# Two row loops of a five-engine kernel, each placed at the head of a fetch block, closing branch still hinted

## The chip, the cores and the metric

One core of one Trainium2 chip. The metric is the device time of one execution in microseconds (us); of the kernel before there are three runs.

## What is computed

Two layers over x, of shape (1, 128 rows, 256 tokens, 256 channels), float32. Cut to what matters:

```python
x = x + L0(_gn(x))      # 8 heads of 32, full attention within each row
x = x + L1(_gn(x))      # 4 heads of 64, keys within 16 tokens of the query

def _gn(v): # group norm, 32 groups, statistics over all rows and tokens
def L0(x):
    x = layernorm(x); q, k, v = x @ qkv_w.T; gate = sigmoid(x @ gate_w.T + gate_b)
    w = softmax(q k^T + x2d @ x2d_w.T * factor)
    return ((v w) * gate) @ final_w.T + final_b
def L1(x):
    q, k, v = x @ w_in.T + b_in
    w = softmax(where(|i - j| <= 16, q k^T / 8, -inf))
    return (w v) @ w_out.T + b_out
```

## The kernel before

The kernel is written engine by engine. Each of the five engines (TensorE, VectorE, ScalarE, GpSimd and SyncE, in the profile PE, DVE, ACT, POOL and SP) has its own instruction stream, and the streams meet only in semaphores. Each stream has the same plan: a start (constants; statistics of x over 32 chunks of 1024 tokens; the bias of layer 0), then layer 0 over the 128 rows, then the group norm of what layer 0 wrote, then layer 1 over the 128 rows.

One row is one unit of work of 256 tokens. Work on neighbouring rows overlaps: `body0(m)` and `body1(m)` of an engine issue what that engine does for row m, for the row before it (`last`) and for the next two (`nxt`, `far`). On TensorE, `body0` issues projections (`project`, L453, and `project_tokens`, L462), scores (L480), transposes of the probabilities (`turns`, L493), the product with v (`mixes`, L505) and transposes of the normalised tokens (L552). VectorE subtracts the bias and takes the row minimum (`mins`, L868), copies transposed probabilities (`turn_copy`, L879), forms inverses (L874), splits values into two parts (L845, L899, L905, L920) and adds the residual (L856). GpSimd normalises probabilities (L354).

All ten row loops (five engines, two layers) come from one helper, `over_rows`, which unrolls four rows:

```python
for m in range(-before, UNROLL):
    body(Row(None, m))
with eng.bass.Fori(0, ROWS // UNROLL - 2, engines=[eng.engine], hint_back_edge=True) as i:
    for k in range(UNROLL):
        body(Row(i, UNROLL + k))
for m in range(ROWS - UNROLL, ROWS + after):
    body(Row(None, m))
```

So rows 4 to 123 run in a loop of 30 passes of four rows, and the rows ahead and behind are straight code. The loop runs on its own engine alone, with no barrier between engines. Its body begins with a BRANCH_PREFETCH_HINT for the closing branch (`hint_back_edge`) and ends with an add to the counter and a COMPARE_BRANCH back to the body's first instruction; all of these have line L96. In the built program the body of layer 0 has 385 instructions on VectorE, 129 on GpSimd and 42 on SyncE; on TensorE it has 640 matmuls, each with a weight load of its own, and 112 others. Over the start's chunks runs another helper, `over_chunks` (L107), whose loops have neither hint nor placement.

Of the kernel before, what the change touches and what calls it, by code (L numbers as in the profile page):

```python
# [29 lines left out]
ROWS, TOK, CH = 128, 256, 256  # L30
# [22 lines left out]
UNROLL = 4  # L53
# [38 lines left out]
def over_rows(eng, before, after, body):  # L92

    for m in range(-before, UNROLL):
        body(Row(None, m))
    with eng.bass.Fori(0, ROWS // UNROLL - 2, engines=[eng.engine], hint_back_edge=True) as i:  # L96
        for k in range(UNROLL):
            body(Row(i, UNROLL + k))
    for m in range(ROWS - UNROLL, ROWS + after):
        body(Row(None, m))  # L100
# [11 lines left out]
def conv_preact_kernel(nc, xT, x_nat, pairT, w0_d, wf0_d, pair_w, vec0, w1_d, wf1_d, vec1, bv1, ident_d, group_d, band_d, x1T, outT):  # L112
# [5 lines left out]
    with ExitStack() as ctx:  # L118
# [167 lines left out]
        def _(sp):  # L286
# [18 lines left out]
            def rows(n, of, to):  # L305
                def body(m):
                    if (m + -1).exists:

                        wait(sp, y_done[n], m.times(CB))
                        apart(sp, sp_passed)  # L310
                        sp.dma_start(to[:, :, (m + -1).tokens()], y_sb[:, (m.base - 1) % 2]
                                     ).then_inc(y_out[n][(m.base - 1) % 2], 16)
                    if (m + 3).exists and (m.loop is not None or m.base + 3 < ROWS):
                        slot = (m.base + 3) % XSLOTS
                        sp.dma_start(x_sb[:, slot], of[:, :, (m + 3).tokens()]).then_inc(x_in[n][slot], 16)
                        if n == 0:

                            wait(sp, g_done[0], (m + 3).times(1, -1))
                            apart(sp, sp_passed)
                            sp.dma_start(x_tok[:, (m.base + 3) % 2], x_tok_v[:, bass.ds((m + 3).times(TB), TB), :]  # L320
                                         ).then_inc(x_tok_in[(m.base + 3) % 2], 16)

                over_rows(sp, 3, 1, body)
                for s in range(2):
                    sp.wait_ge(y_out[n][s], 16 * ROWS // 2)
# [6 lines left out]
        def _(pool):  # L332
# [13 lines left out]
            def body0(m):  # L346
# [31 lines left out]
                if nxt.exists:  # L378
                    norms(nxt, 0)

            over_rows(pool, 2, 0, body0)

            pool.wait_ge(turn_ps[0][1], PAIRS0 * ROWS)
# [3 lines left out]
            def body1(m):  # L387
                for s in range(HP):
# [11 lines left out]
                    if r.exists:  # L400
                        wait(pool, inv_done[1], r.times(HP, g + 1))
                        apart(pool, pool_passed)
                        for a in range(2):
                            for ib in range(TB):
                                w = prob1[:, r.base % 2, g, a, ib, ib * (TOK - WIN):ib * (TOK - WIN) + WIN]
                                pool.tensor_scalar(w, w, row_inv1[:, r.base % 2, g, a, ib:ib + 1], 1.0,  # L406
                                                   ALU.mult, ALU.mult).then_inc(norm_done[1], 1)

            over_rows(pool, 2, 0, body1)

# [665 lines left out]
```

## Time and profile before

| | us |
|---|---|
| median of 3 runs | 3883.28 |
| lowest, highest | 3879.12, 3885.64 |
| profiled execution | 3882.37 |
| its span, first to last instruction | 3880.5 |
| TensorE busy | 3584.0 (92%) |
| VectorE busy | 3097.5 (80%) |
| ScalarE busy | 2583.5 (67%) |
| GpSimd busy | 1994.2 (51%) |

How to read it: times are from the span's start. TensorE has two rows of its own, PE for the matmuls and PEld for the weight loads, which overlap them. "Idle before" is the time an engine stood still ahead of a group, and the name behind the arrow is what ended it; "issue" means that the profile shows nothing that it waited for. [...]

### The profile page before, as it was taken

The page shows a single profiled execution, that of the slowest core. Times are in us where ns is not written, and L with a number is a line of the kernel's source. Part 1 is how long each engine was busy: PE and PEld are TensorE (multiplying, and loading weights), DVE is VectorE, ACT ScalarE, POOL GpSimd, SP SyncE. Part 2 cuts the span into 40 slices and gives each one's busy share as a digit, 9 for nine tenths or more (in the row PEclk, how much of TensorE's full clock was granted, in tenths as well). Part 3 has the DMA queues.
Part 4 walks back from the last instruction along what each step waited for, and adds up shares of the span by engine and source line. Part 5 has one row for each costly group of instructions (what it writes and reads, how often), then busy time and mean ns, then how long its engine had stood idle before and what let it go on. Part 6 is the DMA issues. An engine that isn't in the chain of part 4 may idle for free.

```text
span 3880.5 us, 120998 instructions
## 1 busy us (share of the span) xinstructions
PE 3584.0 (92%) x36234; PEld 3025.6 (78%) x36234; DVE 3097.5 (80%) x11357; ACT 2583.5 (67%) x8615; POOL 1994.2 (51%) x3722
## 2 busy tenths in 40 slices
PE   4579999999999999999999997999999999999998
PEld 1167778778877787878877876888888888888887
DVE  4479999999999999999999996666667676666666
ACT  1158888888888888888888884555555555555554
POOL 0056666666666666666766663333333333333333
PEclk7589999999999999999999998999999999999999
DMA  9911111111111111111111110111111111111111
GB/s 366 350 44 50 48 42 49 49 49 42 47 49 49 46 43 49 49 49 41 49 49 49 45 44 31 44 43 49 43 49 43 49 43 49 43 49 45 47 47 41
DMA packets 189031, 238.40 MB, mean 61 GB/s; under 512 B 11824, under 2 KB 176176, under 8 KB 184752
## 3 DMA queue, kind: packets, MB, share of 16 engines
q1 hardware_dynamic: 184368, 204.17, 16.6%
q10 hardware_dynamic: 4608, 33.56, 2.3%
q8 instruction: 28, 0.46, 0.1%
q14 instruction: 27, 0.22, 0.0%
HBM read 170.57 MB, written 67.11 MB: 61 GB/s over the span
## 4 chain that ended last, share of the span: by engine, by line
PE 48%; DVE 18%; issue 13%; POOL 10%; ACT 5%; DMA 3%; DVEq 1%; ACTq 0%; POOLq 0%; SPq 0%
PE work L453 22%; PE work L462 5%; POOL prob L354 5%; PE turn L493 5%; PE turn L601 5%; PE mix L614 5%; ACT prob L686 4%; PE score L480 3%; DMA x_chunk<-xT 3%; PE score L584 3%; DVE att L999 2%; DVE kT L920 2%; POOL g_tok L368 2%; POOL g_tok L365 2%; DVE att L905 2%
## 5 line engine op out<-in xcount | busy, mean ns | idle before, releaser
L354 POOL TENSOR_SCALAR prob<-prob,row_inv 128x256 f32<-128x256 f32 x2048 | 1049.2, 530 | 681.0 <-DVE row_inv L874 668.4
L453 PE MATMUL work<-src,w 128*128 128x256 f32 x7680 | 1075.8, 289 | 40.1 <-DVE y_sb L856 29.9
L453 PEld LDWEIGHTS work<-src,w 128*128 128x128 f32 x7680 | 946.6, 189 | 161.8 <-issue 84.5
L686 ACT ACTIVATE prob<-prob,row_min 128x256 f32<-128x256 f32 x2048 | 1022.9, 504 | 38.9 <-DVE row_min L868 38.9
L868 DVE CUSTOM_DVE_ANT_0 prob<-score,neg_bias 128x256 f32<-128x256 f32 x2048 | 752.9, 419 | 112.2 <-PE score L480 101.5
L406 POOL TENSOR_SCALAR prob<-prob,row_inv 128x160 f32<-128x160 f32 x1024 | 387.8, 397 | 668.6 <-DVE row_inv L992 668.6
L748 ACT ACTIVATE prob<-prob,row_min 128x160 f32<-128x160 f32 x1024 | 426.5, 418 | 437.8 <-DVE row_min L971 437.8
L493 PE MATMUL turn<-ident,prob 128*128 128x128 f32 x4096 | 626.3, 275 | 35.4 <-DVE probT L879 29.9
L692 ACT COPY probT<-turn 128x512 f32<-128x512 f32 x512 | 299.4, 585 | 349.5 <-PE turn L493 349.5
L493 PEld LDWEIGHTS turn<-ident,prob 128*128 128x128 f32 x4096 | 462.7, 141 | 78.5 <-POOL prob L354 47.8
L453 PE MATMUL work<-att,wf 128*128 128x256 f32 x3072 | 433.4, 291 | 19.1 <-DVE att L999 2.3
L462 PE MATMUL work<-w,src 128*128 128x256 f32 x3072 | 422.8, 287 | 1.2 <-issue 1.2
L453 PEld LDWEIGHTS work<-att,wf 128*128 128x128 f32 x3072 | 383.5, 191 | 39.7 <-DVE att L999 37.0
L462 PEld LDWEIGHTS work<-w,src 128*128 128x128 f32 x3072 | 374.2, 188 | 29.8 <-issue 29.6
L686 ACT ACTIVATION_READ_ACCUMULATOR prob<-prob,row_min 128x1 f32 x2048 | 392.3, 192 | 0.0
L879 DVE COPY probT<-turn 128x512 f32<-128x512 f32 x512 | 350.3, 684 | 25.2 <-PE turn L493 9.3
L971 DVE CUSTOM_DVE_ANT_0 prob<-score,band 128x160 f32<-128x160 f32 x1024 | 269.7, 320 | 68.5 <-PE score L584 68.5
L601 PE MATMUL turn<-ident,prob 128*128 128x128 f32 x2048 | 307.7, 273 | 1.5 <-issue 1.5
L480 PE MATMUL score<-kT,nqT 32*128 32x256 f32 x6144 | 251.7, 294 | 56.6 <-DVE kT L920 54.2
L1004 DVE COPY probT<-turn 128x320 f32<-128x320 f32 x256 | 124.5, 486 | 215.2 <-PE turn L601 215.2
L480 PEld LDWEIGHTS score<-kT,nqT 32*128 32x128 f32 x6144 | 200.3, 184 | 109.3 <-issue 109.3
L395 POOL TENSOR_SCALAR g_tok<-x_sb,gn_scale,gn_shift 128x256 f32<-128x256 f32 x256 | 139.0, 550 | 271.0 <-DMA x_sb<-x1T 270.6
(86 smaller groups left out, 5316.1 us busy)
## 6 DMA issues: line engine op xcount, KB each, us to landing
pair_chunk<-pairT ACTq DMA_DIRECT2D x32, 1024.0 KB, 7.5
x_chunk<-xT SPq DMA_DIRECT2D x32, 1024.0 KB, 8.0
x_sb<-xT SPq DMA_DIRECT2D x128, 256.0 KB, 3.4
x_tok<-x_nat SPq DMA_DIRECT2D x128, 256.0 KB, 3.4
x1T<-y_sb SPq DMA_DIRECT2D x128, 256.0 KB, 2.2
x_sb<-x1T SPq DMA_DIRECT2D x128, 256.0 KB, 2.9
outT<-y_sb SPq DMA_DIRECT2D x128, 256.0 KB, 2.2
prob<-w_d SPq DMA_DIRECT2D x1, 1024.0 KB, 8.4
```

Of the source, the lines that this page charges most:

```text
L354: pool.tensor_scalar(prob[:, h, ib], prob[:, h, ib], row_inv[:, h, ib:ib + 1], 1.0, ALU.mult, ALU.mult).then_inc(norm_done[0], 1)
L406: pool.tensor_scalar(w, w, row_inv1[:, r.base % 2, g, a, ib:ib + 1], 1.0, ALU.mult, ALU.mult).then_inc(norm_done[1], 1)
L453: ins = pe.matmul(out[:, cb], w[:, of_w, kb, cols + cb * P:cols + (cb + 1) * P], x[:, of_x, kb], start=n == 0, stop=n == len(terms) - 1)
L462: ins = pe.matmul(out[:, tb], x[:, of_x, kb, tb * P:(tb + 1) * P], w[:, of_w, kb, cols:cols + CH], start=n == 0, stop=n == len(terms) - 1)
L480: ins = pe.matmul(score[:, h, ib], nqT[q, r.base % 2, of_q, hg, ib * P:(ib + 1) * P], kT[q, r.base % 2, of_k, hg], start=n == 0, stop=n == ...
L493: ins = pe.transpose(turn[:, jb * TOK + ib * P:jb * TOK + (ib + 1) * P], prob[:, h, ib, jb * P:(jb + 1) * P], ident[:])
L601: ins = pe.transpose(turn[:, n * P:(n + 1) * P], prob1[:, m.base % 2, g, a, ib, jb * P:(jb + 1) * P], ident[:])
L686: act.activation(prob[:, h, ib], prob[:, h, ib], ACT.Exp, bias=row_min[:, h, ib:ib + 1], scale=-1.0, accum_out=row_sum[:, h, ib:ib + 1]).t ...
L692: act.copy(probT[:, h // HPG, h % HPG].rearrange("p b t -> p (b t)"), turn[:]).then_inc(turn_done[0][0], 1)
L748: act.activation(w, w, ACT.Exp, bias=row_min1[:, nxt.base % 2, s, a, ib:ib + 1], scale=-1.0, accum_out=row_sum1[:, nxt.base % 2, s, a, ib: ...
L868: dve.tensor_tensor_reduce(prob[:, h, ib], score[:, h % HPG, ib], neg_bias[:, ib, h], 1.0, 3.0e38, ALU.add, ALU.min, row_min[:, h, ib:ib + ...
L879: dve.tensor_copy(probT[:, h // HPG, h % HPG].rearrange("p b t -> p (b t)"), turn[:]).then_inc(turn_done[0][1], 1)
```

## The change

```diff
-    with eng.bass.Fori(0, ROWS // UNROLL - 2, engines=[eng.engine], hint_back_edge=True) as i:
+    with eng.bass.Fori(0, ROWS // UNROLL - 2, engines=[eng.engine], hint_back_edge=True, head_slot={eng.engine: 0}) as i:
```

On VectorE, at the entry of the loop of layer 0 (the last rows of straight code, then the loop; "ISA" is the mark, and the hint is the body's first instruction):

```order
 L845 TENSOR_TENSOR src<-xnT,src 128x512
 L879 COPY probT<-turn 128x512
+L96 ISA
 L96 UNCONDITIONAL_BRANCH
 L96 BRANCH_PREFETCH_HINT
```

One mark is added; nothing else on this engine changes place.

On TensorE, at the entry of the loop of layer 1:

```order
 L584 MATMUL score<-kT,nqT 128x160 x12
 L453 MATMUL work<-src,w 128x256 x12
+L96 ISA
 L96 UNCONDITIONAL_BRANCH
 L96 BRANCH_PREFETCH_HINT
```

Again one mark, and the order of all matmuls stays. The other engines and the other layer show the same.

## Rows read from the trace of the kernel before

**Rows 1.** The page, busy us, share of the span and instructions by engine.
```profile
PE 3584.0 (92%) x36234; PEld 3025.6 (78%) x36234; DVE 3097.5 (80%) x11357; ACT 2583.5 (67%) x8615; POOL 1994.2 (51%) x3722
```

**Rows 2.** Busy time by stage: stage, its length, then each engine's.
```profile
core 0: us, PE busy (x) PEld busy (x) DVE busy (x) ACT busy (x) POOL busy (x), PEclk, DMA share, GB/s
...
367.00:2314.00 1947.00, 1841.04 (x20396) 1554.73 (x20389) 1789.87 (x6611) 1599.40 (x5099) 1323.89 (x2203) 1.00 0.16 47
...
2512.00:3828.00 1316.00, 1302.49 (x12035) 1144.93 (x12035) 910.58 (x3470) 714.20 (x2661) 476.16 (x1158) 1.00 0.15 46
```

**Rows 3.** Line L96, all instructions; durations in ns, least/median/most.
```profile
L96 PEldq BRANCH_PREFETCH_HINT  x60: 31/31/50, 297.8 to 3783.4; - x60
...
L96 DVEq BRANCH_PREFETCH_HINT  x60: 39/39/61, 299.3 to 3785.1; - x60
...
L96 POOLq COMPARE_BRANCH  x60: 44/49/65, 365.0 to 3827.1; - x60
...
L96 PEldq COMPARE_BRANCH  x60: 88/223/249, 365.4 to 3828.6; - x60
...
L96 DVEq COMPARE_BRANCH  x60: 55/61/84, 366.4 to 3830.3; - x60
```

**Rows 4.** Waits from 367 to 2314 us: us in total, times, longest.
```profile
DVE prob L868 <- issue: 5.6, 28, 0.2
```

**Rows 5.** Timeline of weight loads at the heads of four rows.
```profile
533.94 0.78 PEld L480 LDWEIGHTS score<-kT,nqT 32*128 32x128 f32 x24 [0.17 <-issue]
...
550.72 0.78 PEld L480 LDWEIGHTS score<-kT,nqT 32*128 32x128 f32 x24 [0.17 <-issue]
...
567.59 0.78 PEld L480 LDWEIGHTS score<-kT,nqT 32*128 32x128 f32 x24 [0.25 <-issue]
...
584.28 0.77 PEld L480 LDWEIGHTS score<-kT,nqT 32*128 32x128 f32 x24 [0.17 <-issue]
```

**Rows 6.** The page, DMA queues of the whole run: packets, MB, share.
```profile
q8 instruction: 28, 0.46, 0.1%
q14 instruction: 27, 0.22, 0.0%
```

**Rows 7.** DMA queues from 299 to 367 us, the first pass of layer 0.
```profile
q8 instruction: 6, 0.10, 0.6%
q14 instruction: 5, 0.04, 0.2%
```

**Rows 8.** DMA queues from 367 to 2314 us, then from 2512 to 3828 us.
```profile
## 3 DMA queue, kind: packets, MB, share of 16 engines
q1 hardware_dynamic: 94238, 90.85, 15.5%
issues: line engine op xcount, KB each, median us to landing
...
q1 hardware_dynamic: 62612, 60.36, 14.7%
```

**Rows 9.** Timeline of weight loads, layer 0: heads of the first four passes.
```profile
298.31 0.77 PEld L480 LDWEIGHTS score<-kT,nqT 32*128 32x128 f32 x24 [0.17 <-issue]
...
366.17 0.78 PEld L480 LDWEIGHTS score<-kT,nqT 32*128 32x128 f32 x24 [0.36 <-issue]
...
433.24 0.78 PEld L480 LDWEIGHTS score<-kT,nqT 32*128 32x128 f32 x24 [0.26 <-issue]
...
500.40 0.78 PEld L480 LDWEIGHTS score<-kT,nqT 32*128 32x128 f32 x24 [0.25 <-issue]
```

**Rows 10.** Layer 1: weight loads at three pass heads; queues from 2464 to 2512.
```profile
2465.82 0.46 PEld L601 LDWEIGHTS turn<-ident,prob 128*128 128x128 f32 x4
...
2511.31 0.46 PEld L601 LDWEIGHTS turn<-ident,prob 128*128 128x128 f32 x4
...
2556.79 0.46 PEld L601 LDWEIGHTS turn<-ident,prob 128*128 128x128 f32 x4
...
q8 instruction: 2, 0.03, 0.3%
q14 instruction: 1, 0.01, 0.1%
```

**Rows 11.** GpSimd's timeline behind layer 0's loop; DMA queues from 2360.5 to 2363.
```profile
2359.93 0.94 POOL L354 TENSOR_SCALAR prob<-prob,row_inv 128x256 f32<-128x256 f32 x2 [1.03 <-DVE row_inv L874]
2362.51 0.93 POOL L354 TENSOR_SCALAR prob<-prob,row_inv 128x256 f32<-128x256 f32 x2 [1.64 <-issue]
...
q14 instruction: 1, 0.01, 1.2%
```

## The prediction

> **What bounds the kernel now.** I read four things: who is busy, what a loop's closing branch costs today, whether instructions are fetched while the loops run, and what a wait for a fetch costs.
>
> Who is busy: the page gives TensorE 92%, VectorE 80%, GpSimd 51% of the span [rows 1]. By stage, TensorE works 1841.04 of 1947 us in the stretch that the loop of layer 0 fills and 1302.49 of 1316 us in that of layer 1 [rows 2]. So TensorE sets the pace, VectorE (1789.87 of 1947 us) stands close behind in layer 0, and what is to matter must make one of these two late or early, in nearly every pass. The two loops together take some 3,300 us, 60 passes; the straight code before, between and behind them takes the rest.
>
> What the edge costs: on its sequencer, each engine has 60 hints and 60 closing branches, at 31 to 39 ns a hint and 44 to 61 ns a branch, 223 ns on TensorE [rows 3]. What of this reaches the work? In layer 0, VectorE stands idle 0.20 us behind the edge with nothing to wait for, "issue", 28 times and 5.6 us in all; TensorE's weight loads show 0.25 us of idle where they show 0.17 us at the head of a row inside the pass [rows 4, 5]. The rows start at 533.94, 550.72, 567.59 and 584.28 us: the row that ends in the edge takes 16.87 us, the next 16.69, the one before 16.78 [rows 5]. What is lost at the edge is made up in the row behind it.
>
> Whether instructions are fetched: the page has two queues of kind "instruction", with 28 and 27 packets in the whole run [rows 6]. 11 of them lie in the first pass of layer 0 (6 and 5) [rows 7]. From 367 to 2314 us, 29 passes, and from 2512 to 3828 us, 29 passes of the other loop, there is none: the data queue is the only one listed [rows 8]. So today every engine keeps its whole body, wherever its head lies, and no back edge waits for a fetch. The first pass of layer 0 takes 366.17 - 298.31 = 67.86 us, the second and third 67.07 and 67.16 us [rows 9]: streaming the body in for the first time costs about 0.7 us, once. In layer 1 two passes take 45.49 and 45.48 us, the first of them while 3 packets still land [rows 10].
>
> What a fetch costs where it isn't hidden: GpSimd finishes at 2360.87 us and starts again at 2362.51 with no releaser, 1.64 us, and the one packet of that window is an instruction packet [rows 11]. That is the nearest row to a jump to code that is not there.
>
> **The change part by part.** It touches the entry of two loops on five engines; each gets one alignment mark before the entry branch, and nothing in the body. Hint, body and closing branch are the same instructions in the same order.
>
> (1) The 58 steady passes. There is no fetch to remove, so the gain is 0. Cover: none is needed, since the work hidden does not exist. The lower bound is that the idle behind the edge on VectorE in layer 0 vanishes with a better placed head, -5.6 us [rows 4]; I take 0, since the closing branch is still taken and its target still has to be started from. The upper bound is a new miss, see the second rival; 0 is nearest to the rows, which show none in 58 passes with heads at ten unplaced addresses.
>
> [...]
>
> (3) First passes. The body is still streamed once; 0.7 us stays [rows 9], at best it goes: -0.7.
>
> (4) Straight code behind the loops. All of it moves against the block boundaries. The one wait for a fetch on GpSimd [rows 11] may go, move to where it is hidden, or be joined by another: -1.6 to +1.6 us, and I take 0.
>
> Sum: 0 + 0.6 + 0 + 0 = +0.6 us on the profiled execution's 3882.37 us, 3883.0; the median of the three runs lies 0.9 us above that execution, so 3883.9, say 3884. Bounds of the sum without a steady effect: 0 - 0.7 - 1.6 = -2.3 and 6.6 + 1.6 = +8.2 us.
>
> [...]
>
> **The rivals.**
>
> *Fetches at the back edge that the placement removes (faster).* A body that straddles one block more than is held would be refetched in each pass. Price: up to 1.64 us [rows 11] in each of layer 0's 30 passes, 49 us, so 3835 us. For it: nothing in the trace, unless fetches pass unrecorded. Against it: no packet in the loops [rows 8], and an edge row only 0.08 us longer than its neighbour [rows 5]. Chance 0.05. [...]
>
> *A body that the placement makes one block too long (slower).* At the head of a block, VectorE's 385 instructions end with the closing branch as number 385. The packets of the second queue are half as big as those of the first (0.22 MB in 27 against 0.46 MB in 28 [rows 6]); if the larger ones are whole blocks of 256 places, the smaller ones hold 128. 385 is 3 x 128 + 1, so the branch alone would stand in a fourth piece. If reaching it calls up the next piece, and that takes the place of the head, each back edge waits for a fetch that the hint, one body earlier, does not prevent. It lies on VectorE, close to the bound in layer 0. Price: up to 1.64 us x 30, 49 us, so 3932 us; from 7.8/30 = 0.26 us per pass it decides the sign. Against it: unplaced, the same body also touches four such pieces at any offset, and it shows no refetch [rows 8]. Chance 0.06.
>
> *Entries that miss.* As in (2) with its upper price: 3883.3 + 3.3 to 8.2, about 3888 us. For it: a head moved by over 128 places lies two of the small pieces further. Against it: happens only twice. Chance 0.15, of which 0.03 is over the bound for slower.
>
> *The edge gets cheaper.* The 5.6 us of VectorE's idle go, 3878 us. Chance 0.03.
>
> *The mark does nothing,* since the loader leaves the heads where they are: 3883.3 us. The time alone would not tell this from my forecast. Chance 0.08.
>
> **How the numbers follow.** My forecast, no steady effect and a cheap entry, has the remaining 0.63, at 3884 us. A measurement of this kernel tells apart 0.2%, 7.8 us. Faster by more than that is only the first rival, 0.05. Slower are the second and the costly end of the third, 0.06 + 0.03 = 0.09. The rest is 0.86. The range runs from 3878 (the edge gets cheaper; also -2.3 us and 3 us of the spread of the runs shown, 3879.12 to 3885.64) to 3891 (the upper bound of the sum, +8.2, on 3883.3, less half a microsecond). Left out are the two rivals with a refetch and the tail of the third, about 0.13.
>
> **What would show it.** In the profile of the changed kernel: the instruction queues empty again in both loops, with about 28 and 27 packets plus two or three; passes of 67.2 and 45.5 us on TensorE; closing branches as long as before; a start of the first pass in layer 0 that is later by under 2 us against the work before it. The forecast is wrong if instruction packets turn up inside the loops, if a pass changes by over 0.13 us, or if the stretch between the loops changes by over 5 us.

## The result, and the profile after

The changed kernel takes 3897.18 us (median of 8 runs, 3893.21 to 3900.44) against 3882.59 us (8 runs, 3879.12 to 3893.81); the ratio, estimated over all runs, is 1.0032, 95% interval 1.0021 to 1.0043, so 12.4 us slower, from 8 to 17 (the medians alone lie 14.6 us apart). The forecast was no change, 3884 us, 3878 to 3891. It was wrong: a loss of over 0.2% had 9% of the chances.

The page of the changed kernel, its first lines and the two instruction queues:

```profile
span 3896.0 us, 121008 instructions
...
PE 3583.6 (92%) x36234; PEld 3024.1 (78%) x36234; DVE 3096.9 (79%) x11357; ACT 2583.2 (66%) x8615; POOL 1994.5 (51%) x3722
...
q8 instruction: 30, 0.49, 0.1%
q14 instruction: 34, 0.28, 0.0%
```

The work is the same to the microsecond [rows 1]. Ten more instructions (the loader's jumps, one per loop) and nine more packets of code, 2 large and 7 small ones [rows 6]. That the queues of kind "instruction" carry code, and the one with the large packets TensorE's, shows in the experiments below: with TensorE alone placed they have 30 and 27 packets, with the other four placed 28 and 34. The queues of kind "hardware_dynamic" carry the data: q1 and q10 of the kernel before move 204.17 and 33.56 MB, and its page gives 170.57 MB read from HBM and 67.11 MB written. So the time lies in waits. Where? The wait behind the edge in the 29 later passes of layer 0, as in [rows 4], and the queues of the 29 later passes of each loop, as in [rows 8]:

```profile
DVE prob L868 <- issue: 5.4, 28, 0.2
```

```profile
q1 hardware_dynamic: 94403, 90.99, 15.9%
issues: line engine op xcount, KB each, median us to landing
...
q1 hardware_dynamic: 62603, 60.34, 15.0%
issues: line engine op xcount, KB each, median us to landing
```

No packet of code in the passes, and the same idle behind the edge. The heads of the first three passes of layer 0 in the weight loads' timeline, as in [rows 9], with the last group ahead of the loop (more groups lie between the second line and the third):

```profile
302.68 0.45 PEld L493 LDWEIGHTS turn<-ident,prob 128*128 128x128 f32 x4
308.82 1.36 PEld L480 LDWEIGHTS score<-kT,nqT 32*128 32x128 f32 x24 [5.70 <-issue]
...
378.32 0.79 PEld L480 LDWEIGHTS score<-kT,nqT 32*128 32x128 f32 x24 [0.30 <-issue]
...
445.50 0.78 PEld L480 LDWEIGHTS score<-kT,nqT 32*128 32x128 f32 x24 [0.25 <-issue]
```

The second pass takes 67.18 us, as before. But TensorE stands idle for 5.70 us where it enters the loop, 0.17 before, with nothing to wait for that the profile shows. (The figure in brackets is the gap, 308.82 less 302.68 + 0.45, but for rounding.) The rows with a q behind the engine's name are its sequencer's: PEldq has at L96 the 60 hints at 31 ns, register instructions (60 times FUSED_REGOPS at 50 ns and ALU_OP at 32 ns) and the branches. These name the instruction:

```profile
L96 POOLq COMPARE_BRANCH  x62: 38/49/65, 302.3 to 3845.8; - x62
L96 PEldq COMPARE_BRANCH  x62: 80/223/5526, 302.8 to 3847.3; - x62
```

There are 62 branches instead of 60 [rows 3], on each of the five engines, the two new ones being the loader's jumps over the unused places. The one at layer 0's entry lasts 5526 ns, the one at layer 1's 1133 ns. A second stall stands behind the loop of layer 0, which ends at 2326.05 us:

```profile
2326.62 0.30 PEld L480 LDWEIGHTS score<-kT,nqT 32*128 32x128 f32 x8 [0.17 <-issue]
2330.85 0.93 PEld L480 LDWEIGHTS score<-kT,nqT 32*128 32x128 f32 x16 [3.92 <-issue]
```

In the kernel before, the same group of 24 runs through behind the exit:

```profile
2314.54 0.78 PEld L480 LDWEIGHTS score<-kT,nqT 32*128 32x128 f32 x24 [0.17 <-issue]
```

In the changed kernel it breaks after eight. By stage, from TensorE's own sequencer (the MOVE that sets the counter, and the first and last closing branch of each loop), in us:

| stage | before | after | difference |
|---|---|---|---|
| start, to layer 0's loop | 297.73 | 302.73 | +5.00 |
| entry and first pass, layer 0 | 67.66 | 74.88 | +7.22 |
| 29 passes, layer 0 | 1948.56 | 1948.44 | -0.12 |
| exit of layer 0 to the entry of layer 1 | 149.86 | 154.20 | +4.34 |
| entry and first pass, layer 1 | 45.59 | 47.84 | +2.25 |
| 29 passes, layer 1 | 1319.21 | 1319.19 | -0.02 |
| the rest | 51.90 | 48.71 | -3.19 |

The start cannot be read as the change's: in the profiles of the experiments below it lies between 295.75 and 304.52 us with no relation to what was placed (304.52 where only layer 1 was). The rest moves between 48.7 and 51.9 us likewise. The two ends of layer 0's loop, 7.2 and 4.3 us, are what has to be explained. The stage behind the exit differs between profiles too: over all the runs of this document it takes 148.1 to 152.9 us where TensorE does not stall at the exit and 154.0 to 157.3 where it does. So the stall is certain, and its size is to be read from the weight loads and the times. The 2.25 us at layer 1's entry do not show in the time: the run that places layer 0 alone loses as much, within the intervals.

The stall at the entry is 5.7 us and the stage 7.2 us longer. The lowered clock accounts for the difference, by an estimate: 5.2 us at a mean of 0.64 do the work of 3.3 us at the full clock, 1.9 us lost. Busy time by stretch, with the granted clock (third number from the right), at the entry, behind it, and behind the stall at the exit:

```profile
302.80:308.80 6.00, 0.57 (x6) 0.33 (x4) 1.66 (x4) 1.48 (x6) 5.12 (x9) 0.74 0.39 108
308.80:314.00 5.20, 5.17 (x52) 3.72 (x53) 2.26 (x10) 2.35 (x8) 1.06 (x1) 0.64 0.01 3
314.00:330.00 16.00, 15.00 (x171) 12.55 (x170) 14.67 (x57) 12.49 (x41) 8.64 (x17) 1.00 0.18 50
...
2330.80:2337.00 6.20, 6.15 (x48) 4.33 (x48) 3.41 (x16) 2.55 (x9) 1.56 (x2) 0.53 0.01 3
```

After each idle stretch TensorE runs for some microseconds at a granted clock of 0.50: in slices of 0.5 us it reads 0.50 from 306.0 to 312.5 us and 0.99 to 1.00 behind that, and 0.50 again from 2330.0 to 2336.5 us (0.64 and 0.53 are means over the stretch). The 24 weight loads take 1.36 us at the entry instead of 0.78. In the kernel before, the granted clock is 1.00 all through both ends of the loop.

### The profile page after: what moved, and what is told of

Read it like the earlier page. It is cut to its first block, busy times and chain, and to the rows that moved or that the text cites. A ratio compares the mean times of both kernels' runs of the same rounds, so it can differ in the third digit from the quotient of the medians.

```text
span 3896.0 us, 121008 instructions
## 1 busy us (share of the span) xinstructions
PE 3583.6 (92%) x36234; PEld 3024.1 (78%) x36234; DVE 3096.9 (79%) x11357; ACT 2583.2 (66%) x8615; POOL 1994.5 (51%) x3722
## 3 DMA queue, kind: packets, MB, share of 16 engines
q1 hardware_dynamic: 184368, 204.17, 16.9%
q10 hardware_dynamic: 4608, 33.56, 2.3%
HBM read 170.57 MB, written 67.11 MB: 61 GB/s over the span
## 4 chain that ended last, share of the span: by engine, by line
PE 47%; DVE 18%; issue 14%; POOL 10%; ACT 5%; DMA 4%; DVEq 1%; ACTq 0%; POOLq 0%; SPq 0%
PE work L453 22%; POOL prob L354 6%; PE work L462 5%; PE turn L493 5%; PE turn L601 5%; PE mix L614 5%; ACT prob L686 4%; PE score L480 3%; DMA x_chunk<-xT 3%; PE score L584 3%; POOL g_tok L368 2%; POOL g_tok L365 2%; DVE att L999 2%; DVE kT L920 2%; DVE att L905 2%
```

## The experiments

Each differs from the changed kernel in which loops are placed where; `at` stands for the argument `head_slot`, and `layer` is handed to `over_rows`. Ratios are to the kernel before on the same chip.

**Which layer.**

```diff
+    at = {eng.engine: 0} if layer == 0 else None
```

> Placed heads in layer 0's loops only. Theory (entry and exit fetches): the lost time sits at the two ends of layer 0's loop on TensorE, 5.5 us at its entry (the loader's jump waits for a block that is only just asked for) and some 3.9 us right behind its exit (the body ends 16 places short of a block's end, and the next block is not there). So +8 to +11 us against the kernel before, with the TensorE entry branch at 5.5 us again and layer 1's entry as in the kernel before. Rival A (the start stage became slower by its layout): 5 us more before the first row loop, and little else. Rival B (the passes themselves got slower): passes above 67.2 us.

Measured: ratio 1.0032, 1.0020 to 1.0044, 12.4 us: the whole loss. First pass of layer 0 75.47 us, stage behind the exit 157.31, 29 passes 1949.73 us (1948.44 in the changed kernel, and up to 1949.69 in runs that lose nothing), start 295.75: rivals A and B are out. The other layer alone (`layer == 1`):

> Placed heads in layer 1's loops only. Theory: VectorE, ScalarE, GpSimd and SyncE wait 3.2 to 3.6 us each at layer 1's entry, side by side, and TensorE about 1 us; +2 to +4 us in all, the first pass of layer 1 absorbing part. Layer 0's entry and exit as in the kernel before. Rival A: 5 us in the start stage here too. Rival B: passes of layer 1 above 45.5 us.

Measured: ratio 0.9999, 0.9990 to 1.0008, no difference that can be told. The expectation was off in a telling way: of four engines only VectorE waited 3 us (2.98 from MOVE to hint); ScalarE, GpSimd and SyncE needed 0.52 to 0.56, TensorE 0.48. Without the padding in layer 0 their code lies elsewhere, so that the same mark asks for a jump of another length. That the price hangs on how far the jump goes fits this, but how far each one went was not measured.

**Which engine.**

```diff
+    at = {eng.engine: 0} if eng.engine == mybir.EngineType.PE else None
```

> TensorE's two loops placed, the other engines' not. Theory: nearly all of layer 0's loss is TensorE's own (5.5 us entry, 3.9 us exit), layer 1 gives 0 to 1 us: +8 to +11 us. Rival C (the waits of the engines add up, one after the other): only +5 us or less here, and the rest in the run that places the other four.

Measured: ratio 1.0027, 1.0016 to 1.0037, 10.5 us. The long branch is there again:

```profile
L97 PEldq COMPARE_BRANCH  x62: 80/223/5026, 304.5 to 3848.9; - x62
```

The complement, `None` for TensorE and place 0 for the others:

> The other four engines' loops placed, TensorE's not. Theory: in layer 0 ScalarE and SyncE wait 4.4 to 4.6 us at their entry (their jump passes over a whole piece of code), VectorE and GpSimd do not; TensorE is held by ScalarE for 1 to 4 us. In layer 1 all four wait about 3.3 us, worth 2 to 3 us. Together +3 to +7 us, less than the sum with the run that places TensorE alone would ask for, since the waits lie side by side. Rival C: +8 us or more.

Measured: ratio 1.0001, 0.9992 to 1.0010, no difference where 3 to 7 us were expected. The entry waits are there (ScalarE 4.78, SyncE 5.01 us from MOVE to hint in layer 0; 2.8 to 3.4 us on all four in layer 1), and the first pass of layer 0 takes 69.96 us instead of 67.66, but of this at most 4 us can be in the time. Rival C is out: the loss is TensorE's.

**Entry and exit apart.** TensorE's body of layer 0 has 1520 instructions, 16 short of six blocks of 256: in the trace a pass has 704 matmuls, 704 weight loads and 112 others. (The description of the kernel gives 640 matmuls; the 64 of L505 run as 128, and by 640 the sum would come out wrong.) At place 0 the closing branch leaves 16 places up to the block's end. Place 64 changes both ends:

```diff
+    at = {eng.engine: 64} if eng.engine == mybir.EngineType.PE and layer == 0 else None
```

> Only TensorE's loop of layer 0 is placed, at place 64 of a block instead of 0. Theory: unplaced, that head lies some 3 to 25 places into a block, so place 64 is in the same block and the jump finds its code: entry branch to hint under 0.5 us instead of 5.2 to 5.7. The body's 1520 instructions then end 48 places into a seventh block, so the code behind the exit is there: no 3.9 us of idle. No more than 1 us slower than the kernel before, against the 10.5 us of the run that places TensorE at 0. Rival D (any placement jump costs its 5 us): +5 us or more. Rival E (the exit's stall comes from the longer program, not from where the body ends): mid stage again 154 us or more, against 149.9.

Measured: ratio 1.0001, 0.9992 to 1.0010. The entry branch and the exit's group of weight loads:

```profile
L97 PEldq COMPARE_BRANCH  x61: 80/223/299, 299.4 to 3827.6; - x61
...
2315.70 0.78 PEld L481 LDWEIGHTS score<-kT,nqT 32*128 32x128 f32 x24 [0.17 <-issue]
```

No branch of TensorE lasts over 299 ns, from MOVE to hint it takes 0.46 us, the exit's group runs through, and the stage behind it is 148.38 us. One mark and one jump, as before, but a shorter jump and no loss: D and E are out. Then the entry alone:

```diff
+    at = {eng.engine: 64} if eng.engine == mybir.EngineType.PE and layer == 0 else None
...
+    if at:
+        eng.addr_align(256, offset=0, max_nops=0)
```

> As the run with place 64, but with a second mark ahead of it that first sends TensorE to the next block's place 0: the entry misses, the exit does not. Theory: entry 5.2 to 5.7 us again, first pass some 74 us, mid stage as with place 64; +5 to +7 us in all. Rival: if the exit's stall is a late echo of the entry's, it comes back here, +10 us.

Measured: ratio 1.0011, 1.0002 to 1.0020, 4.3 us (1 to 8), where 5 to 7 were expected. The stall now stands ahead of the MOVE, so the stage table would put it into the start; the weight loads show it:

```profile
296.23 0.45 PEld L496 LDWEIGHTS turn<-ident,prob 128*128 128x128 f32 x4
302.91 1.37 PEld L483 LDWEIGHTS score<-kT,nqT 32*128 32x128 f32 x24 [6.22 <-issue]
```

There is no stall at the exit, where the group of 24 takes 0.78 us. And the exit alone, by one mark in TensorE's stream far ahead, where it is idle:

```diff
             pe.wait_ge(weights_set, sum(len(scales) for _, _, scales in weights))
+            pe.addr_align(256, offset=223, max_nops=0)
```

> No loop is placed; one mark in TensorE's code ahead of the first rows, where TensorE stands idle for 10 us, shifts all behind it so that layer 0's head falls on place 4 with no jump at the entry. The body then ends 12 places short of a block's end. Theory: entry 0.1 us as before, first pass under 69 us, but some 4 us of idle in the weight loads right behind the exit; +4 to +6 us. Rival D: 0 us, since there is no jump at the loop.

Measured: ratio 1.0014, 1.0005 to 1.0023, 5.4 us (2 to 9), with no jump at any loop. The first pass is 67.89 us, the stage behind the exit 154.02, and the stall is there:

```profile
2318.88 0.30 PEld L482 LDWEIGHTS score<-kT,nqT 32*128 32x128 f32 x6 [0.17 <-issue]
2322.83 1.14 PEld L482 LDWEIGHTS score<-kT,nqT 32*128 32x128 f32 x18 [3.66 <-issue]
```

It breaks after 6 weight loads; with the head at place 0 it broke after 8. Two weight loads with their matmuls are four instructions, and the head is four places further on: the stall is a block's boundary (0 + 1520 + 16 and 4 + 1520 + 12 both come to 1536, six times 256). 4.3 + 5.4 = 9.7 us, against 10.5 us (6 to 14) for TensorE placed at 0. The same arithmetic bounds the unplaced head: it lies at place 16 or later, since the kernel before has no stall at its exit, and before place 64, which the jump reached without a wait.

**A placement without loss.**

```diff
+NEAR = {mybir.EngineType.PE: (64, 144), mybir.EngineType.DVE: (0, 96), mybir.EngineType.Activation: (80, 176), mybir.EngineType.Pool: (208, 0), mybir.EngineType.SP: (130, 224)}
...
+    at = {eng.engine: NEAR[eng.engine][layer]}
```

> All ten loops placed, hint kept, but each at a place that its jump reaches inside the block it already stands in or the piece behind it: TensorE 64 and 144 (layer 0, layer 1), VectorE 0 and 96, ScalarE 80 and 176, GpSimd 208 and 0, SyncE 130 and 224. Theory: no entry waits over 1 us on any engine, and TensorE's body of layer 0 ends past a block's boundary, so no stall at the exit: within 2 us of the kernel before. Rival D (the placement itself costs, wherever it lands): +8 us or more, as with place 0.

Measured: ratio 0.9999, 0.9990 to 1.0008. All ten loops are placed, with 62 branches on each engine:

```profile
L98 PEldq COMPARE_BRANCH  x62: 80/218/238, 298.5 to 3833.3; - x62
```

The longest is 238 ns, and no engine takes over 0.65 us from MOVE to hint. What costs is the place, 0 on TensorE, not placing.

**What the hint does.** The prediction took the absence of packets in the passes to mean that the bodies simply stay. The kernel before without the hint:

```diff
-    with eng.bass.Fori(0, ROWS // UNROLL - 2, engines=[eng.engine], hint_back_edge=True) as i:
+    with eng.bass.Fori(0, ROWS // UNROLL - 2, engines=[eng.engine], hint_back_edge=False) as i:
```

> The kernel before without the hint of the closing branch, nothing placed. Theory: the hint is why the block behind the body is not fetched while the loop runs and why the head stays loaded; without it VectorE (385 instructions, four pieces of 128) runs on into the next piece and finds its head gone at each back edge: instruction packets in every pass and 3 us or more per pass of layer 0, +90 us or more. Rival F: the bodies stay loaded in any case and the hint is only an instruction: same passes, 67.2 us, time within 6 us of the kernel before, no packets in the loops.

Measured: 4013.27 us, ratio 1.0330, 1.0314 to 1.0345, 128 us slower. Its queues from 400 to 2250 us, and VectorE's timeline at one back edge:

```profile
q1 hardware_dynamic: 84048, 81.02, 14.5%
q14 instruction: 129, 1.06, 0.2%
```

```profile
659.08 0.18 DVE L875 RECIPROCAL row_inv<-row_sum 128x4 f32<-128x4 f32 x1 [2.96 <-issue]
...
661.34 0.42 DVE L869 CUSTOM_DVE_ANT_0 prob<-score,neg_bias 128x256 f32<-128x256 f32 x1 [1.10 <-issue]
```

Five small packets per pass, a pass of 71.70 us instead of 67.17 (medians), and 4.5 us x 29 = 131 us. VectorE stands idle for 2.96 and 1.10 us there with nothing to wait for. Rival F is out; the queue with the large packets has none from 400 to 2250 us, and it is TensorE's (30 instead of 28 when TensorE alone is placed), so TensorE's body stays. Then place 0 everywhere without the hint:

> All loops at place 0 as in the changed kernel, but without the hint. Theory: placement does not stand in for the hint. VectorE's 385 instructions touch four pieces of 128 at any offset, so it still loses its head at each pass: about 4.4 us a pass of layer 0, +125 us or more, with instruction packets in every pass. Rival (what counts is the number of blocks of 256, three unplaced and two placed): no packets in the passes and at most +15 us.

Measured: ratio 1.0013, 1.0003 to 1.0023, 5 us. TensorE's branches, and the queues from 400 to 2250 us:

```profile
L97 PEldq COMPARE_BRANCH  x62: 76/208/5214, 302.6 to 3844.7; - x62
...
q1 hardware_dynamic: 89760, 86.53, 15.6%
```

No packets in the passes. The theory was wrong and its rival's number right: place 0 does stand in for the hint on VectorE. TensorE's entry stalls as before, but its exit does not (the stage behind it is 149.39 us), at the very place where the hinted loop stalls. The large packets tell why. Here the queue takes one more at 368.0 us, as the first pass ends, and the next only behind the exit. In the changed kernel the last packet begins at 357.2 us and the next at 2328.6, 2.6 us after the last closing branch. So without the hint the block behind the body is there in time, and with it that block comes only after the exit. This is the view of 367.9 to 368.9 us without the hint, then of 2328 to 2329.6 us in the changed kernel:

```profile
q8 instruction: 1, 0.02, 6.3%
...
q8 instruction: 1, 0.02, 3.8%
```

Why does place 0 help VectorE? Either two blocks of 256 stay loaded (a body of 385 touches two from place 0 and three from any place past 127), or four pieces of 128 stay and the fifth is asked for only once the fourth is under way, which at place 0 never comes, since instruction 385, the closing branch, is the first of the fourth. Both are the author's suppositions; the 128 is an estimate, half of 256 as the small packets are half of the large ones (1.06 MB in 129 against 0.46 MB in 28, 8.2 and 16.4 KB each). Place 100 tells them apart. From there the body still touches two blocks and four pieces, as from place 0, but it goes 101 instructions into the fourth piece:

```diff
+    at = {eng.engine: 100 if eng.engine == mybir.EngineType.DVE and layer == 0 else 0}
```

> As the run with all loops at place 0 and no hints, but VectorE's loop of layer 0 at place 100: 100 + 385 = 485, still two blocks of 256. Theory G (four pieces of 128 stay; the fifth is asked for once the fourth is under way, which at place 0 never happens since the closing branch is the fourth's first instruction): the fourth piece is now entered with 101 instructions to go, so refetches in each pass, 71.7 us, +125 us or more. Theory H (what stays is two blocks of 256): no packets in the passes, 67.2 us, about +5 us as at place 0.

Measured: 3976.78 us, ratio 1.0239, 1.0224 to 1.0255, and from 400 to 2250 us

```profile
q1 hardware_dynamic: 85680, 82.60, 14.7%
q14 instruction: 131, 1.07, 0.2%
```

The refetch is back in every pass, five packets of 8 KB each time: theory H is out, and G fits, though its size was put too high (93 us over the kernel before, where 125 or more were expected). Whether exactly four pieces are held was tried with no other length of body. Last, no hints and only VectorE's loop of layer 0 at place 0:

> No hints; the only placed loop is VectorE's of layer 0, at place 0. Theory: of all ten loops only that one lost its head without the hint, so passes of layer 0 are 67.2 us, and since TensorE is neither placed nor hinted, it waits neither at the entry nor at the exit: within 2 us of the kernel before. Rival: other engines' loops need the hint or the placement too: 71.7 us a pass as without hints, +125 us.

Measured: 3879.94 us, ratio 0.9987, 0.9978 to 0.9996, with 28 and 27 packets in all, none in the passes. So of the ten loops only VectorE's of layer 0 needs the hint or the place. It is the fastest version of the study, by 5 us (2 to 9) under the kernel before, which is less than the 0.2% that the prediction named as its bound. What in it is faster was not tracked down; its 29 passes of layer 0 take 1947.11 us, 1.45 less than in the kernel before.

## Why the prediction was wrong

**What bounds the kernel, and the 58 steady passes (step 1): right.** TensorE sets the pace, the passes did not change (67.18 and 45.5 us), and no fetch was to be had. The reason given for it was incomplete: VectorE's body of layer 0 stays loaded because of the hint (no packet from 400 to 2250 us with it, 129 without), not "wherever its head lies". Both rivals with a refetch failed: with the hint there is no refetch that a placement could remove, and at place 0 there is none even without the hint.

**The entries (step 2): the first term that failed.** It took the block behind as loaded and the jump as one taken branch, +0.6 us for both loops. Measured: 5.5 us of branch, 7.2 us of stage at layer 0's entry, and 4.3 us (1 to 8) in the time where only this entry misses. The inference "a fetch runs well ahead of its use" was drawn from the mean spacing of packets, 11 us. What counts is where the head stood. TensorE's unplaced head stood 16 to 63 places behind a block's start, and the next packet began only 2.1 us after it even in the kernel before. Straight code takes some 11 us over a block (an estimate, 67.86 us for 6 packets) and hid this fetch in the kernel before, where no idle of the weight loads from 296 to 330 us is over 0.72 us; the jump passed over 190 to 240 places at once and met it head on, with 5.70 us. In the changed kernel the packet began 2.4 us after the branch did, and the branch ended 3.1 us after that. The upper price, 1.64 us [rows 11], was too low as well: GpSimd's packet there begins at 2360.85 us, just as the engine runs dry at 2360.87, so by the 2.4 us between branch and packet above the fetch had been asked for beforehand (an estimate), and the row shows only its uncovered rest. From MOVE to hint, entries that miss took 2.8 to 5.7 us; only TensorE's in layer 1 took less, 1.3 us. And no term held the clock (0.64 for 5.2 us), some 1.5 us at this entry.

**First passes (step 3)** are in the entry's 7.2 us; the gain allowed there did not come.

**The straight code behind the loops (step 4): right in naming the boundaries, wrong in size and in leaving it at 0.** It was put at -1.6 to +1.6 us by the same row. The end of TensorE's body against the block's boundary gives 3.7 to 4.5 us of idle each time it comes close, and 5.4 us (2 to 9) in the time where only this exit stalls. So this term, too, failed: the block behind the loop was taken as fetched as well as any other, and with the hint it is not. The count could be had in advance: 1520 instructions from place 0 end 16 short of a boundary.

**The rivals.** "Entries that miss" named the mechanism but sized it by [rows 11], 3888 us, and gave it 0.03 beyond the bound. Its argument against, that it happens only twice, does not help where once costs 4 to 5 us. "A body one block too long" named the same arithmetic on VectorE (385 = 3 x 128 + 1), and drew the wrong conclusion: the lone closing branch in the fourth piece is the harmless case, with no packet from 400 to 2250 us at place 0 without the hint. "Fetches at the back edge that the placement removes" found its case only without the hint: there the passes hold 129 packets unplaced and none at place 0. A window of two blocks of 256, theory H, does not tell VectorE's cases apart: place 0 and place 100 both keep the body within two such blocks, and only place 100 refetches, with 131 packets. They are of 8.2 KB, half the size of those in the first queue (16.4 KB). What fits all the runs is a unit half as large, of which four are held; the number four rests on this one length of body.

**The signs.** None of the three that were to show the forecast wrong came: no packets in the loops, no longer pass, and 4.3 us between the loops, under the 5 named. What did show it stood among the signs of its being right: a start of the first pass later by under 2 us (5.5 measured), closing branches as long as before, and 28 and 27 packets plus two or three (30 and 34). Two readings of the prediction are slightly off, with nothing hanging on them: the row with the edge is 0.09 and 0.18 us longer than its neighbours, not 0.08, and the chances left out of the range add up to 0.14.

**What stays open.** Why the start stage differs by up to 9 us between profiled executions; where exactly the unplaced heads lie, since the program's own count leaves out what stands ahead of it; why a missed entry costs TensorE 5.5 us in layer 0 and 1.3 us in layer 1; and why a refetching pass costs 4.5 us unplaced and 3 us at place 100.

## What to carry to other kernels

Placing the hinted loops at a block's head gained nothing here, where the instruction queues were empty in the passes (58 passes without a packet, 12.4 us lost); look there first, and count the body in the built program. A padding jump was free where it stayed close (place 64 on TensorE, 0.46 us from MOVE to hint, ratio 1.0001) and cost a fetch where it passed into the next block (place 0, 5.2 to 5.7 us). With the hint on, the code behind TensorE's loop was fetched only after the exit (2.6 us after the last closing branch), so a closing branch 12 or 16 places ahead of a block's end cost 3.66 and 3.92 us of idle, and one 48 places past it none. In this kernel places a little behind the unplaced heads did both. On the engine that sets the pace the misses count about in full (with TensorE alone placed, 5.2 and 4.2 us of idle, 10.5 us in the time, 6 to 14), and its clock falls with them (to 0.50, for 6.8 and 3.4 us in that run); on the other four together they came to no difference that can be told.

## What the hardware showed that was not expected

- A jump to code not loaded, from MOVE to hint, with the hint on: 5.2 to 5.7 us on TensorE, 4.4 to 5.0 us on ScalarE and SyncE, 2.8 to 3.6 us on any of the four in layer 1 (1.2 to 1.3 us on TensorE there).
- The hint has a price at the exit: with it, the block behind the body is not fetched in 30 passes (the packet begins at 2328.6 us, the loop ends at 2326.05) and comes some 4 us late (3.66 to 4.46 us of idle where the boundary is near); without it, it is there (the packet begins at 368.0 us, as the first of the 30 passes ends).
- After its two stalls of 5.7 and 3.9 us in the changed kernel TensorE's granted clock was 0.64 and 0.53 on average over the next 5.2 and 6.2 us, then 1.00 again.
- VectorE without the hint refetches a body of 385 instructions in every pass at place 100 (131 packets from 400 to 2250 us) and in none at place 0 (no packet from 400 to 2250 us).
